# Building the token-row base from a second copy of the image on GpSimd

**Trace summary.** One profiled execution on the slowest core, in us unless ns is written; L12 is line 12 of the kernel. 1 busy time (PEld: TensorE's weight loads), 2 busy tenths in 40 slices (PEclk: granted clock), 3 DMA queues, 4 the chain that ended last, 5 costly groups with the idle time before them and its releaser, 6 DMA issues.

```text
span 2584.2 us, 45236 instructions
## 1 busy us (share of the span) xinstructions
PE 2517.2 (97%) x15057; PEld 2314.0 (90%) x15057; DVE 2118.7 (82%) x6229; ACT 1812.4 (70%) x3542; POOL 450.2 (17%) x839
## 2 busy tenths in 40 slices
PE   6999999999999999999999999999999999999997
PEld 5889998999988999889998999899998999989996
DVE  6896788878888788887788878888779887898677
ACT  4767766677667776777767767677776777667765
POOL 0000221012210131101311013010140102301135
PEclk9999999999999999999999999999999999999999
DMA  1000000000000000000000000000000000000000
GB/s 39 1 19 1 4 10 1 22 4 7 7 4 19 4 7 7 23 1 4 10 4 23 1 4 10 4 22 2 4 10 4 22 1 4 13 1 4 1 10 13
DMA packets 11317, 23.10 MB, mean 9 GB/s; under 512 B 1360, under 2 KB 7760, under 8 KB 11088
## 3 DMA queue, kind: packets, MB, share of 16 engines
q1 hardware_dynamic: 11088, 20.20, 2.2%
HBM read 10.76 MB, written 9.44 MB: 8 GB/s over the span
## 4 chain that ended last, share of the span: by engine, by line
PE 72%; DVE 18%; ACT 5%; issue 3%; POOL 1%; DMA 0%; SPq 0%; ACTq 0%; DVEq 0%; POOLq 0%
PE ps L1178 21%; PE ps L1180 20%; PE ps L1179 20%; PE ps L1198 10%; DVE row_space L977 5%; DVE pt_lo L992 4%; ACT row_space L731 1%; PE ps L1323 1%; DVE pt_lo L1072 1%; ACT row_space L783 1%; DVE t_tok L1015 1%; DVE pt_lo L1077 1%; ACT pt_hi L742 1%; DVE gn_raw L854 1%; DVE xg_lo L937 1%
## 5 line engine op out<-in xcount | busy, mean ns | idle before, releaser
L742 ACT ACTIVATE pt_hi<-ps 128x384 fp32r<-128x384 f32 x864 | 416.8, 488 | 283.6 <-PE ps L1198 282.8
L992 DVE TENSOR_TENSOR pt_lo<-ps,pt_hi 128x384 fp32r<-128x384 f32 x864 | 474.5, 553 | 118.7 <-ACT pt_hi L742 116.4
L977 DVE TENSOR_SCALAR_CACHE_REDUCE row_space<-ps,key_bias 128x512 f32<-128x512 f32 (+1 forms) x720 | 492.9, 691 | 46.7 <-PE ps L1180 46.5
L731 ACT ACTIVATE row_space<-row_space,negmax 128x512 f32<-128x512 f32 (+2 forms) x432 | 403.0, 933 | 89.1 <-DVE negmax L986 88.2
L1198 PE MATMUL ps<-ident,row_space 128*128 128x128 f32 x2736 | 444.2, 273 | 3.7 <-ACT row_space L731 3.7
L1198 PEld LDWEIGHTS ps<-ident,row_space 128*128 128x128 f32 x2736 | 346.8, 141 | 73.8 <-ACT row_space L731 5.9
L1178 PE MATMUL ps<-pt_hi,v_hi 128*128 128x384 f32 x864 | 352.7, 408 | 13.9 <-DVE pt_lo L992 6.7
L1077 DVE TENSOR_TENSOR pt_lo<-row_space,pt_hi 128x768 fp32r<-128x768 f32 x260 | 251.5, 968 | 93.7 <-ACT pt_hi L792 93.3
L783 ACT ACTIVATE row_space<-ps,shift 128x768 f32<-128x768 f32 x260 | 234.0, 900 | 132.6 <-PE ps L1180 127.9
L1178 PE MATMUL ps<-pt_hi,tn_hi 128*128 128x384 f32 x864 | 304.8, 353 | 7.2 <-DVE pt_lo L1077 5.8
L1179 PE MATMUL ps<-pt_lo,tn_hi 128*128 128x384 f32 x864 | 292.9, 339 | 0.0
(11 more groups left out here) (207 smaller groups left out, 5380.4 us busy)
## 6 DMA issues: line engine op xcount, KB each, us to landing
x_chan<-x SPq DMA_DIRECT2D x24, 384.0 KB, 4.1
y<-acc SPq DMA_DIRECT2D x48, 192.0 KB, 1.9
t_tok<-eb SPq DMA_DIRECT2D x1, 516.0 KB, 5.3
t_tok<-ew SPq DMA_DIRECT2D x1, 516.0 KB, 6.1
row_space<-wqkv SPq DMA_DIRECT2D x1, 192.0 KB, 3.4
se_sb<-se SPq DMA_DIRECT2D x1, 68.0 KB, 4.6
biases<-channel SPq DMA_DIRECT2D x1, 2.0 KB, 4.9
```

The source lines that it names most:

```text
L731: act.activation(part, part, ACT.Exp, bias=negmax[:, r:r + 1], accum_out=dparts[:, n, r, u:u + 1]).then_inc(p_rows_ready, 1)
L742: act.activation(pt_hi[:, slot, :], ring_bank(step)[:, 0:BW], ACT.Copy)\
L977: dve.tensor_scalar(row_part(n, r, a, w), ring_bank(step)[:, 0:w], key_bias[:, row:row + 1], None, ALU.add, ALU.max, accum_out=mx[:, row % ...
L992: dve.tensor_tensor(pt_lo[:, slot, :], ring_bank(step)[:, 0:BW], pt_hi[:, slot, :], ALU.subtract).then_inc(pt_lo_ready, 1)
```

**Starting point.**

- median of 3 executions: 2583.87 us (2582.97 to 2584.84)
- profiled execution: 2585.89 us, its span 2584.2 us
- granted TensorE clock, mean: 0.996
- PE (TensorE matmul) busy: 2517.2 us, 97%
- DVE (VectorE) busy: 2118.7 us, 82%
- ACT (ScalarE) busy: 1812.4 us, 70%
- POOL (GpSimd) busy: 450.2 us, 17%
- chain that ended last: PE 72%, DVE 18%, ACT 5%
- DMA: 23.10 MB, mean 9 GB/s

**Computes.**

```python
# layer 0
g = _gn(x)                                   # 32 groups
q, k, v = Wq @ g + bq, Wk @ g + bk, Wv @ g + bv
attn = softmax(q.T @ k)                      # 2304 x 2304
y = sigmoid(relu(mean(g) @ se_w1.T) @ se_w2.T)
x = x + gamma * (v @ attn.T) + g * y         # x + g*y is the "base"
# layer 1
t = to_tokens(x)
t = t + softmax(ln(t) @ ln(t).T) @ ln(t)
t = t + moe(ln(t))                           # 8 experts, top 2
```

**Modification.** The host hands over a second copy of the image in token rows (`tokens`). The DMA loads it straight into `t_tok`, in two parts a batch. The scale and the shift of each channel are spread over 128 columns by VectorE (`spread`), transposed once a batch by TensorE (`rows`, two transposes), and copied by ScalarE to `base_rows`, where every partition holds all 128 scales and all 128 shifts. GpSimd then multiplies and adds (`baset`, two operations of 128 x 384 a block). The `base` steps on ScalarE, the 18 transposes of the image a batch and the six copies from PSUM are gone. The slots of `baset` move, the image load of the next batch is released by `xgnorm` and not by the last `baset`, `ring_banks` sets the order of its free banks once a batch (near the last block's `pt`), and in the last block `pv` goes ahead of `pt` in slot 4 and `rowsum` moves to slot 2.

```diff
-BASE_TILES = {(1, 9): [0], (2, 10): [1], (3, 9): [2], (3, 12): [3], (4, 10): [4], (4, 12): [5]}
+BASE_TILES = {(1, 9): [0], (2, 6): [1], (3, 6): [2], (4, 6): [3], (5, 6): [4], (5, 14): [5]}
...
-         ('xgnorm', 0)], (6, 11): [('se_in',)], (6, 13): [('xgnorm', 1)], (6, 16): [('se_out',)], (6, 17): [('xgnorm', 2)]}
+         ('xgnorm', 0)], (6, 11): [('se_in',)], (6, 13): [('xgnorm', 1)], (6, 16): [('se_out',)], (6, 17): [('xgnorm', 2), ('spread',)]}
...
-    values_lead = n >= 2 and j < 2
+    values_lead = n >= 2 and j < 2 or n == NB and j == 4
...
+    if n == 1 and j == 5:
+        s.append(("rows", b, 0))
     s += [("baset", b, m) for m in BASE_TILES.get((n, j), [])]
...
-        s += [(kind, b, n - 2) for kind in ("rowsum", "ln", "lnapply", "lnhigh", "lnlow") if j == L0_SLOTS[kind]]
+        s += [(kind, b, n - 2) for kind in ("rowsum", "ln", "lnapply", "lnhigh", "lnlow")
+              if j == (2 if kind == "rowsum" and n == NB else L0_SLOTS[kind])]
...
 PROJECT_SLOTS = {0: [('xg', 0)], 2: [('xg', 1)], 4: [('xg', 2)], 10: [('qproj', 0), ('vproj', 0)], 12: [('vproj', 1)],
-                 16: [('base', 0)], 18: [('vproj', 2)], 19: [('vproj', 3), ('qproj', 1)], 20: [('vproj', 4), ('vproj', 5)],
-                 22: [('base', 1)], 35: [('base', 2)]}
+                 18: [('vproj', 2)], 19: [('vproj', 3), ('qproj', 1)], 20: [('vproj', 4), ('vproj', 5)]}
...
-FIRST_BLOCK = {0: [('fold', 0)], 1: [('fold', 1)], 4: [('fold', 2), ('foldsplit',)], 5: [('base', 0)], 8: [('base', 1)],
-               9: [('base', 2)]}
+FIRST_BLOCK = {0: [('fold', 0)], 1: [('fold', 1)], 4: [('fold', 2), ('foldsplit',)]}
...
+def ring_order(left):
+
+    order = [0, 1, 2, 3, 4, RING0, RING0 + 1]
+    turn = -left % len(order)
+    return order[turn:] + order[:turn]
...
     free = [RING0, RING0 + 1, 0, 1, 2, 3, 4]
     had, bank, before = {}, {}, {}
+    ring_index = {step: i for i, step in enumerate(RING)}
+    ordered = -1
     for step in PLAN:
         kind, b = step[0], step[1]
+        if kind == "pt" and step[2] in (2, 3) and ordered < b:
+            left = ring_index["pt", b, NB - 1, NT - 1] + 1 - ring_index[step]
+            if not set(free[-3:]) & set(ring_order(left)[:2]):
+                free, ordered = ring_order(left), b
...
+            def load_tokens(b, u):
+                tiles = slice(0, 4 * TPB) if u == 0 else slice(4 * TPB, NT)
+                sp.dma_start(t_tok[:, tiles, :], tokens[b][:, tiles, :]).then_inc(tokens_loaded[u], 16)
+
+            sp.wait_ge(e_split, 2)
+            load_tokens(0, 0)
+            load_tokens(0, 1)
...
-                    sp.wait_ge(ring_full, filled(("baset", b, NB - 1)))
+                    sp.wait_ge(xg_norm_ready, at(xg_norm_ready, "xgnorm", b, LB - 1))
...
+                    sp.wait_ge(expert_added, at(expert_added, "expert", b, 3, TPB - 1))
+                    load_tokens(b + 1, 0)
+                    sp.wait_ge(o1_added, at(o1_added, "o1add", b, NB - 1))
+                    load_tokens(b + 1, 1)
...
+                if kind == "baset":
+                    m = step[2]
+                    t = t_tok[:, TPB * m:TPB * (m + 1), :]
+                    shape = [128, TPB, 128]
+                    pool.wait_ge(base_rows_ready, at(base_rows_ready, "rows", b, 0))
+                    pool.wait_ge(tokens_loaded[m // 4], 16 * (b + 1))
+                    pool.tensor_tensor(t, t, base_rows[:, 0, :].unsqueeze(1).broadcast_to(shape), ALU.mult)\
+                        .then_inc(base_scaled, 1)
+                    pool.wait_ge(base_scaled, at(base_scaled, *step))
+                    pool.tensor_tensor(t, t, base_rows[:, 1, :].unsqueeze(1).broadcast_to(shape), ALU.add)\
+                        .then_inc(base_tok_ready, 1)
...
-                elif kind == "base":
-                    u = step[2]
-
-                    act.wait_ge(xg_norm_ready, at(xg_norm_ready, "xgnorm", b, LB - 1))
-                    cols = slice(u * LW, (u + 1) * LW)
-                    act.activation(x_chan[:, cols], x_chan[:, cols], ACT.Identity, bias=yshift, scale=yscale)\
-                        .then_inc(base_done, 1)
+                elif kind == "rows":
+                    act.wait_ge(ring_full, filled(step))
+                    if b:
+                        act.wait_ge(base_tok_ready, at(base_tok_ready, "baset", b - 1, NB - 1))
+                    act.activation(base_rows[:, :, :], tiled(ring_bank(step)[:, 0:256]), ACT.Copy).then_inc(base_rows_ready, 1)
...
-                elif kind == "baset":
...
-                    act.activation(t_tok[:, TPB * m:TPB * (m + 1), :], tiled(ring_bank(step)[:, 0:BW]), ACT.Copy)\
-                        .then_inc(base_tok_ready, 1)
...
+                elif kind == "spread":
+                    if b:
+                        dve.wait_ge(ring_full, filled(("rows", b - 1, 0)))
+                    dve.tensor_copy(rows_src[:, :, :], gs[:, 9:11].unsqueeze(2).broadcast_to([128, 2, 128])).then_inc(rows_spread, 1)
...
-                elif kind == "baset":
-                    m = step[2]
-                    pe.wait_ge(base_done, at(base_done, "base", b, m // 2))
-                    transpose3(step, lambda k: x_chan[:, m * BW + k * 128:m * BW + (k + 1) * 128])
+                elif kind == "rows":
+                    wait_ring(step)
+                    pe.wait_ge(rows_spread, at(rows_spread, "spread", b))
+                    for k in range(2):
+                        ins = pe.transpose(ring_bank(step)[:, k * 128:(k + 1) * 128], rows_src[:, k, :], ident[:, :])
+                    ins.then_inc(ring_full, 1)
...
+        "tokens": np.asarray(x).reshape(B, C, NT, TILE).transpose(0, 3, 2, 1),
```

More of the change, by code:

```diff
@@ L214, in first_stage @@
           ("score", 0, 0, 0, 4), ("row_max", 0, 0, 0), ("exp", 0, 0, 0, 0)]
-    rest = {8: [("gn_norm", 0)], 10: [("se_in", 0)], 13: [("se_out", 0)]}
+    rest = {8: [("gn_norm", 0)], 10: [("se_in", 0)], 13: [("se_out", 0)], 14: [("spread", 0)]}
     merge(rest, {j: [("vproj", 0, m)] for j, m in {6: 1, 7: 2, 8: 3, 10: 4, 12: 5}.items()})
@@ L271 @@
     "fold": ["ring_full", "bias_left"], "foldsplit": ["bias_folded", "e_hi_ready", "e_split"],
-    "xgnorm": ["xg_norm_ready"], "xg": ["xg_hi_ready", "xg_lo_ready"], "base": ["base_done"],
+    "xgnorm": ["xg_norm_ready"], "xg": ["xg_hi_ready", "xg_lo_ready"], "spread": ["rows_spread"], "rows": ["ring_full", "base_rows_ready"],
     "fuse": ["ring_full", "fused_hi_ready", "fused_ready"], "vproj": ["ring_full", "v_hi_ready", "key_bias_ready", "v_lo_ready"],
-    "baset": ["ring_full", "base_tok_ready"],
+    "baset": ["base_scaled", "base_tok_ready"],
     "qproj": ["ring_full", "q_hi_ready", "q_lo_ready"],
@@ L290 @@
 LAST = {"score": "score_ready", "s1": "p1_exp_ready", "o1evac": "o1_chan_ready", "o1half": "o1_chan_ready", "fold": "bias_left", "gn_dev": "gn_dev_ready", "gn_var": "gn_var_ready", "se_in": "se_hidden_ready", "se_out": "se_exp_ready",
-        "fuse": "fused_ready", "vproj": "v_lo_ready", "baset": "base_tok_ready",
+        "fuse": "fused_ready", "vproj": "v_lo_ready", "rows": "base_rows_ready",
         "qproj": "q_lo_ready", "pt": "pt_lo_ready", "ot": "o_added", "tnt": "tnt_lo_ready", "o1t": "o1_added",
@@ L345, with build @@
 RING_BANK, BANK_BEFORE = ring_banks()
-def build(nc, x, wqkv, channel, se, ew, eb, y):
+def build(nc, x, tokens, wqkv, channel, se, ew, eb, y):
     ctx = ExitStack()
@@ L378, in build @@
         t_tok = sb("t_tok", [128, NT, 128])
+        rows_src = sb("rows_src", [128, 2, 128])
+        base_rows = sb("base_rows", [128, 2, 128])
         t_late = sb("t_late", [128, 2 * TPB, 128])
@@ L460, in build @@
         xg_lo_ready = signal("xg_lo_ready")
-        base_done = signal("base_done")
+        rows_spread = signal("rows_spread")
+        base_rows_ready = signal("base_rows_ready")
+        base_scaled = signal("base_scaled")
+        tokens_loaded = [signal(f"tokens_loaded{i}") for i in range(2)]
         fused_hi_ready = signal("fused_hi_ready")
@@ L517, in build @@
         y_stored = [signal(f"y_stored{i}") for i in range(2)]
-        signals = {s.name: s for s in (score_ready, p1_exp_ready, o1_chan_ready, base_tok_ready, fused_ready, bias_left, expert_added, terms_ready, gn_dev_ready, gn_var_ready,
+        signals = {s.name: s for s in (score_ready, p1_exp_ready, o1_chan_ready, base_rows_ready, fused_ready, bias_left, expert_added, terms_ready, gn_dev_ready, gn_var_ready,
                                        logit_max_ready, o_added, o1_added, pt_lo_ready, q_lo_ready,
@@ L1377, in _ @@
                 take(step)
-_INS = ["x", "wqkv", "channel", "se", "ew", "eb"]
+_INS = ["x", "tokens", "wqkv", "channel", "se", "ew", "eb"]
 def kernel(x, L0_conv_Wq, L0_conv_bq, L0_conv_Wk, L0_conv_bk, L0_conv_Wv, L0_conv_bv, L0_conv_se_w1, L0_conv_se_w2,
```

**Forecast.** The prediction took TensorE to bound the first attention: 23.6 us of transposes go and 2.6 us come, net 21.0 us, so 2584 - 21 = 2563 us, in a range of 2555 to 2574 us.

**After the run.** The edit hardly moved the run time (-0.25%).

The changed kernel took 2578.33 us (median of 9 executions, 2577.29 to 2580.47) against 2584.84 us of the kernel before (9 executions, 2582.97 to 2586.0): ratio 0.9975, 95% interval 0.9967 to 0.9984. That is 6.5 us faster. The forecast was 2563 us, 21 us faster, in a range of 2555 to 2574 us. The direction came out as told, the size did not, and the time lies above the range.

The account below looks back on a forecast made before the run.

Parts of the forecast that it names:

- 144 transposes are 23.6 us: First attention: removing the scaled image's 144 transposes (18 a batch) frees 23.6 us of TensorE, 21.0 us net of the rows' transposes.
- TensorE bounds the first attention, one for one: First attention: work TensorE no longer does comes off the end almost one for one, if VectorE keeps its pace.
- The two stretches read for the forecast: First attention, 30 us stretches of one batch: TensorE busy 29.10 to 30.00 us, VectorE 26.17 to 28.49.
- The moved steps are worth nothing to a few microseconds: Near the end of the first attention: moved steps and set bank order give nothing to a few microseconds, in either direction.
- forecast 144 us: GpSimd's 96 new operations of 384 columns: about 1.5 us each, some 144 us in all, each wanted many slots later.
- The 26 us of stretched VectorE work: VectorE's work beside GpSimd's 144 us stretched by 18% (26 us), plus 5 us of new waits: 2594 us.
- time of its own: ScalarE loses 24.6 us of scaling and 23.5 us of copies; not the limit, so this buys room only.
- The token loads (9.4 MB): Token loads, 9.4 MB over the whole run: use a DMA share near zero here and are asked for well ahead.

**Why the forecast of 21 us came out as 6.5 us.**

The kernel became 6.5 us faster (ratio 0.9975, 0.9967 to 0.9984) and not 21 us. The mechanism was right in its direction: TensorE lost 128 transposes, and where it sets the time the kernel got shorter. The main cause of the shortfall is the price of a transpose, 0.11 us and not 0.164. Three steps of the forecast were wrong, the first by its size, the second by its place, and the third because the sum put it at nothing.

**"144 transposes are 23.6 us" failed, and this is the largest part.** The forecast took the busy time of the group, 0.164 us a transpose, for its price. Busy time counts the end of each group too, which lies under the next matmul. From start to start a group of three among other transposes takes 0.32 us and not 0.49. Nine idle transposes more an image, put in block 3 of the first attention, where TensorE sets the time, made that block 8.02 us longer over the 8 images, 0.111 us each. At 0.327 us a group (the usual distance from a removed group's start to its neighbour's in the trace, 0.109 a transpose) the 48 groups were worth 15.7 us, and the two transposes of the rows cost 0.22 us an image, 1.8 us, so the net was 13.9 us and not 21.0. That is 7.1 of the 14.5 us that are missing. The Trainium skill, page "Trainium Kernel Development and Optimization", section "Performance Expectations", warns that matmul busy time is a bad metric of the distance to the roofline, since matmuls are pipelined; this trace shows the same for the price of a removed group: the groups fell by 20.5 us, the whole busy time by 9.2.

**"TensorE bounds the first attention, one for one" held in two of its blocks and failed in one.** The first attention of an image runs in six blocks. Blocks 3 and 4 lost two groups each and gained 0.60 to 0.69 us an image each (but for the last image's block 3, 0.14 us), 9.7 us in all. Block 2 gained 0.34 us in the first image and nothing from then on: at its end VectorE runs without a gap, and TensorE waits 1.26 us for `pt_lo`, where it waited 0.73 us before. The same nine transposes that cost 8.0 us in block 3 cost 0.96 us in block 2, all of it in the first image, and the kernel took 2578.2 us with them, as much as without. So a group removed there was worth nothing in seven images: 7 x 0.33 = 2.3 us. The two stretches read for the forecast, 670 to 700 and 790 to 820 us, lie in block 1 and in blocks 5 and 6; they leave out blocks 2, 3 and 4, from which five of an image's six groups went. The kernel before, in block 2 and in block 3 of that image:

```profile
697.00:725.00 28.00, 27.18 (x171) 24.44 (x170) 25.16 (x83) 18.37 (x41) 0.85 (x1) 1.00 0.00 1
725.00:755.00 30.00, 30.00 (x184) 27.15 (x185) 26.02 (x81) 21.21 (x52) 5.20 (x11) 1.00 0.01 2
```

TensorE, whose busy time is the first figure behind the stretch's length, was idle for 0.8 us in block 2 and never in block 3. VectorE's busy share would not have told: 25.16 of 28 us leaves it 2.8 us, but these lie ahead of the backlog and not in it.

**"The moved steps are worth nothing to a few microseconds" left out of the sum what cost 3 us.** `pv` ahead of `pt` in slot 4 and `rowsum` in slot 2 of the last block made that block 0.42 to 0.47 us longer in each of seven images, 3.1 us. Put alone on the kernel before they made it 2.9 us slower (2588.3 us against 2585.4, ratio 1.0012, 1.0002 to 1.0021), block 6 by 3.5 us; taken out of the changed kernel they gave 3.4 us of block 6 back, with a time of 2576.15 us. Three short VectorE steps had stood in a stretch in which VectorE waits for ScalarE's 1.57 us exponential anyway, and now stand behind it. The forecast could have asked what else holds the next step there before it left the moves out of the sum.

The three together: 13.9 - 2.3 - 3.1 = 8.5 us, against 6.5 us measured. The two traces lie 6.0 us apart up to the last score step of the last image's second attention, so there 2.5 us are missing. Of these, 1.3 us are that last second attention, which is longer, and these go with the clock and not with the work. Here are 20 us of it by stage (the mean granted clock is the third figure from the end, 0.5 being 1.2 GHz and 1.0 being 2.4), first in the changed kernel, then in the one with nine more transposes in block 3, which comes to them 4 us later:

```profile
2500.00:2520.00 20.00, 17.96 (x86) 17.06 (x85) 14.99 (x54) 11.49 (x21) 6.06 (x11) 0.83 0.03 11
```

```profile
2504.00:2524.00 20.00, 17.82 (x100) 16.47 (x99) 16.60 (x54) 13.49 (x24) 7.55 (x13) 1.00 0.03 11
```

Both have TensorE wait 2.0 us for `u_tok` in this stretch; the clock was lowered in the one and not in the other. Over all traces the stage's length follows this clock and not the kernel: 139.8 to 139.9 us at 1.00 (the two kernels with nine more transposes, and the kernel before with the moves alone), 141.3 us at 0.91 (the kernel before), 142.6 and 142.9 us at 0.83 (the changed kernel, with and without its moves). Whether the change makes the lower clock likelier, one trace of each does not show. The traced execution of the changed kernel was the slowest of its nine (2580.47 us), and these lie 3 us apart.

The other 1.2 us are small differences without a shown cause. Blocks 3 and 4 gave 9.7 us where 10.5 are reckoned, 0.5 of the gap in the last image. Block 1, reckoned 0.1 us shorter an image, became 0.2 us longer in images 1 to 7 together, and block 2 gave 0.3 us less than the first image alone had gained. Against these stand the second attention of images 0 to 6, 0.6 us shorter in all, and the last image's block 6, 0.35 us shorter. A second estimate of the same sum leaves less open: the kernel before with the moves alone took 2588.3 us, and the two kernels with nine more transposes 2578.2 and 2585.1. With 0.96 and 8.02 us taken off for the nine, they are 11.1 and 11.3 us faster, where 13.9 - 2.3 = 11.6 is reckoned. The changed kernel itself is 9.6 us faster than the one with the moves alone, by the ratios. Each of these ratios has an interval of 2.5 us or more to either side, so this confirms the size and no more.

**What was right.** GpSimd's 96 operations (97 us busy, each 1.01 us; forecast 144 us) slowed nobody: `pt_lo` took 551 ns (553 before), the normalising operation on `t_tok` in the expert stage 412 ns (413), and VectorE's busy time fell by 1.2 us. The 26 us of stretched VectorE work, which the forecast had as the strongest way to a slower kernel, did not come. In part this was luck, as the forecast had not looked at what would run beside the new work. Beside GpSimd's other work the normalising operation in the expert stage does take longer in the changed kernel: 439 ns on average in the 31 cases that lie beside it for over 80% of their time, and 339 ns in the 51 that do not touch it. But none of the normalising operations falls beside one of the 96. There VectorE mostly does `pt_lo` (43.5 us) and the pieces of scores (46 us), which read from PSUM and keep their pace: 553 ns beside and 551 apart, 742 and 742. The Trainium skill, page "SBUF — State Buffer", section "SBUF: two separate sides", says that VectorE and GpSimd share one pair of ports as an exclusive lock, which VectorE takes only in a two-port mode or with both inputs in SBUF. The trace agrees as far as it reaches, since `pt_lo`, with one input in PSUM, kept its duration. ScalarE lost groups of 48.1 us and got one of 3.0, and its busy time fell by 34.6 us. Little of that can have been time of its own, as told: the second attention of images 0 to 6, in which 21 of its 24 scalings ran, became 0.6 us shorter in all. The token loads (9.4 MB) made no engine wait but GpSimd, which had the time.

**What stays open.** The set order of the banks was not run by itself. By the program it alters which earlier step a bank waits for in 12 steps, all of the last image, whose block 6 is 0.35 us shorter while the others are longer, and 0.62 us shorter with the moves undone; what of that is the order's was not tried. The two moves were not run one by one either. In block 2 a pause of about 0.33 us ahead of `qproj` went away too, and was swallowed by the same wait as the removed group. That the router and the gates of the image before make VectorE's backlog there rests on the first image alone, which has neither and no such wait.

**What to carry to other kernels.**

Price a matmul or a transpose by the distance from its start to the start of the next one, with its neighbours as they are, not by its group's busy time. Do it block by block: before counting a saving on the busiest engine, look at the end of that block for a wait of that engine that will take it back, and a few idle instructions put there will tell on the chip. A wait is no reason to move steps: ask what would hold the stage once it is gone.

**What the runs showed of the hardware.**

Three f32 transposes of 128 x 128 took TensorE 0.25 us up to a following matmul and 0.32 us up to another group of transposes, though each was shown with 272 ns and the group with 0.49 us, at a granted clock of 1.00. GpSimd's operation of 384 columns took 1.01 us, where one of 128 took 0.50: by these two, an estimated 0.25 us for the operation and 0.25 us for each 128 columns. VectorE's normalising operation of 128 columns, from SBUF to SBUF, took 439 ns beside GpSimd's work and 339 ns apart from it, while operations that read PSUM did not change (553 and 551 ns). And the same work met a mean clock of 0.83, 0.91 or 1.00 around the same 2.0 us wait, and the last stage took 142.6, 141.3 or 139.8 us: 2.8 us between two traces whose kernels differ in 72 transposes far ahead of it.
